# A mixture kernel on 8 cores: last expert in fp16 splits, earlier verdict of the convergence loop, moved low halves and filler matmuls

**Profile.** How to read it: one execution, slowest core, us unless ns; L and a number is a source line. 1 busy time by engine, 2 the same in 40 slices (tenths; PEclk the granted TensorE clock), 3 DMA queues, 4 the chain that set the end, 5 groups by cost and what they waited for, 6 DMA issues and landing times.

```text
span 202.9 us, 4423 instructions; the slowest of 8 cores (198.1 to 202.9 us)
## 1 busy us (share of the span) xinstructions
PE 174.8 (86%) x1360; PEld 135.9 (67%) x1360; DVE 167.7 (83%) x317; ACT 150.8 (74%) x287; POOL 9.4 (5%) x24
## 2 busy tenths in 40 slices
PE   0267999999986799878889999999999999996973
PEld 0245776678865587435678878888888888873332
DVE  0479979999898978999927887999999999966593
ACT  2089688876977758858776878998889788971661
POOL 6000000000000000000000700030000000000000
PEclk9999999999999699999999999999999999999999
DMA  4999996000790000000019984556000000000001
GB/s 130 258 290 344 313 344 226 0 5 0 236 381 6 2 3 2 0 3 0 0 48 396 310 305 191 207 210 207 0 6 0 3 0 0 3 0 0 0 2 52
DMA packets 4657, 22.74 MB, mean 112 GB/s; under 512 B 782, under 2 KB 1180, under 8 KB 2460
## 3 DMA queue, kind: packets, MB, share of 16 engines
q1 hardware_dynamic: 4636, 22.48, 32.7%
HBM read 22.21 MB, written 0.26 MB: 111 GB/s over the span
## 4 chain that ended last, share of the span: by engine, by line
PE 64%; DVE 13%; ACT 10%; issue 8%; DMA 3%; DVEq 1%; ACTq 0%
PE bank L355 19%; PE bank L634 18%; PE bank L649 10%; PE bank L654 5%; ACT room L849 5%; PE bank L667 3%; DMA head<-in_first 3%; PE bank L350 2%; DVE room L1279 1%; PE bank L437 1%; DVE room L1309 1%; DVE room L1622 1%; DVE main L1617 1%; ACT rough_room L800 1%; DVE pre_room L1254 1%
## 5 line engine op out<-in xcount | busy, mean ns | idle before, releaser
L355 PE MATMUL bank<-parts 128*128 128x256 f16 x228 | 33.7, 305 | 2.9 <-ACT parts L777 1.9
L634 PE MATMUL bank<-hT_hi,w_split_sb 128*128 128x256 f16 x224 | 33.4, 272 | 1.0 <-DVE hT_lo L1465 0.9
L849 ACT ACTIVATE room<-bank,vb_act 128x256 f32<-128x256 f32 x64 | 25.8, 478 | 10.4 <-PE bank L355 10.3
L355 PEld LDWEIGHTS bank<-parts 128*128 128x128 f16 x228 | 24.2, 108 | 8.5 <-issue 3.7
L981 ACT ACTIVATE room<-bank,b_sb 128x256 f32<-128x256 f32 x56 | 23.2, 464 | 5.1 <-PE bank L634 4.8
L634 PEld LDWEIGHTS bank<-hT_hi,w_split_sb 128*128 128x128 f16 x224 | 21.7, 98 | 4.1 <-issue 1.6
L649 PE MATMUL bank<-w_split_sb,room 128*128 128x256 f16 x192 | 22.9, 272 | 0.0
L634 PE MATMUL bank<-hT_lo,w_split_sb 128*128 128x256 f16 x112 | 21.2, 273 | 0.0
L649 PEld LDWEIGHTS bank<-w_split_sb,room 128*128 128x128 f16 x192 | 18.5, 98 | 2.8 <-issue 0.5
L1488 DVE SCALAR_TENSOR_TENSOR w_split_sb<-main,w_split_sb 128x1024 f16<-128x1024 f32 x16 | 19.2, 1218 | 1.1 <-ACT w_split_sb L973 0.9
L355 PE MATMUL bank<-state,parts 128*128 128x256 f16 x128 | 17.9, 272 | 0.3 <-issue 0.3
(11 more groups left out here) (197 smaller groups left out, 302.9 us busy)
## 6 DMA issues: line engine op xcount, KB each, us to landing
main<-in_w SPq DMA_DIRECT2D x10, 1024.0 KB, 11.0
head<-in_w SPq DMA_DIRECT2D x4, 1024.0 KB, 8.4
head<-in_first SPq DMA_DIRECT2D x4, 512.0 KB, 9.8
pre_room<-in_wgT SPq DMA_DIRECT2D x1, 1024.0 KB, 6.9
pre_room<-in_wuT SPq DMA_DIRECT2D x1, 1024.0 KB, 9.1
pre_room<-in_wdT SPq DMA_DIRECT2D x1, 1024.0 KB, 11.8
head<-in_first SPq DMA_DIRECT2D x1, 773.5 KB, 6.4
head<-in_first SPq DMA_DIRECT2D x2, 256.0 KB, 10.5
```

What stands on the lines that cost most here:

```text
L355: last = mm(half_of(bank, m), weights[:, gt, k, m * P:(m + 1) * P], values[:, k], start=(first and k + m == 0), stop=True, skip_group_chec ...
L634: last = mm(p_up[e % 2][half][:, f % 2 * TOK:(f % 2 + 1) * TOK], w1_part(e, part)[:, k, f * P:(f + 1) * P], states[:, k], start=(f % 2 + i ...
L849: last = A(values[:, SCANS[f"{p}{b}"] % 4, m], half_of(held(gt, b), m), func, bias=bias[:, gt * KD + m:gt * KD + m + 1], scale=scale)
```

**Timings so far.**

| what | value |
|---|---|
| time, median of 3 | 204.72 us (204.47 to 204.84) |
| profiled execution | 204.47 us, span of its slowest core (core 5) 202.9 us |
| spans of cores 0 to 7 | 200.2, 199.8, 198.5, 202.6, 198.1, 202.9, 199.1, 201.7 us |
| mean granted clock of cores 0 to 7 | 0.991, 1.000, 1.000, 0.998, 1.000, 0.992, 1.000, 0.992 |
| busy: TensorE, VectorE, ScalarE | 174.8, 167.7, 150.8 us |
| ScalarE sign pass of one weight matrix | 1.99 us |
| first matmuls of the feed-forward | 187.53 us |

**Task.**

```python
def step(h, xs):                                  # gated recurrence over 1024 steps, batch 2, width 256
    z = sigmoid(xzt + h @ U_z + vz); r = sigmoid(xrt + h @ U_r + vr)
    hh = tanh(xht + r * h @ U + vh)
    return (1 - z) * h + z * hh
h = scan(step)
# mixture: 14 experts 256 -> 512 -> 256, gelu, the two best per token by softmax(h @ gate_w.T)
x = x + clip(h + w0 * expert0(h) + w1 * expert1(h), -100, 100)
# modulated mix by cond, then a quantised feed-forward 256 -> 1024 -> 256
y = mix(x, cond)                                  # weight * cond, normalised by dnorm
gate = silu(q127(y) @ tern(w_gate).T); up = q127(y) @ tern(w_up).T
x = x + q127(gate * up) @ tern(w_down).T
```

**Change tried.** In the loop: the matmuls that feed the verdict move ahead of the last `add`, the verdict and the three limits ahead of VectorE's last scan; low halves of x move into the loop's start, one low half of a weight is made later in the body and one behind the loop; four filler matmuls are put ahead of one `add`. The load of expert 5 moves behind the loop. Expert 13 takes its `down` from fp16 splits, ordered so that each half of the tokens is finished by itself. After it, the third matrix's second rounding is made behind `x1`, the row scales of both halves are computed together, and the table of silu is loaded ahead of the last sign pass.

```diff
--- before.py
+++ after.py
@@
 TOL, FAR = 2.0 ** -20, 2.0 ** -13
 ROUND = 1.5 * 2.0 ** 23
 
-WHOLE = (0, NE - 1)
+WHOLE = (0,)
 
 F32, F16, BF16, I32 = mybir.dt.float32, mybir.dt.float16, mybir.dt.bfloat16, mybir.dt.int32
 ALU, ACT = mybir.AluOpType, mybir.ActivationFunctionType
@@
 
 
 
-        LATER = [(2, 0), (3, 0)] + [p for e in range(2, NE - 1) for p in ((e, 1), (e + 2, 0)) if p[0] < NE]
+        LATER = [(2, 0), (3, 0)] + [p for e in range(2, NE) for p in ((e, 1), (e + 2, 0)) if p[0] < NE]
         done_at = {p: i + 1 for i, p in enumerate(LATER)}
 
         block = ctx.enter_context(nc.Block())
@@
             for e in range(MAIN_SLOTS):
                 sp.dma_start(raw(e), a["w12"][e]).then_inc(ld_e[e], 16)
 
-            sp.wait_ge(s["x_lo_made"], NBL - 1)
+            sp.wait_ge(s["x_lo_made"], 2)
             sp.wait_ge(s["w_lo_made"], 3)
             sp.wait_ge(s["u_lo_made"], 3)
             sp.wait_ge(s["cond_made"], 3)
-            for e in range(MAIN_SLOTS, SLOTS):
+            for e in range(MAIN_SLOTS + 1, SLOTS):
                 sp.dma_start(raw(e), a["w12"][e]).then_inc(ld_e[e], 16)
             sp.wait_ge(s["loop_done"], 1)
+            sp.dma_start(raw(MAIN_SLOTS), a["w12"][MAIN_SLOTS]).then_inc(ld_e[MAIN_SLOTS], 16)
             sp.dma_start(l1_raw[:, 0], a["wgT"]).then_inc(s["ld_wg"], 16)
             sp.dma_start(l1_raw[:, 1], a["wuT"]).then_inc(s["ld_wu"], 16)
             sp.dma_start(l1_raw[:, 2], a["wdT"]).then_inc(s["ld_wd"], 16)
@@
                 add("F", R_, 0)
                 add("D", U_, 1)
                 add("F", Z_, 0)
+                pe.wait_ge(s["gates_made"], READ["RF0"])
+                unread(4, held(R_, 0))
                 add("F", U_, 0)
                 pe.wait_ge(s["q_s"], NBL * ROUGH + UPDATES["F0"])
                 project(U_, 2)
@@
                 add("F", U_, 2)
                 add("F", Z_, 3)
                 pe.wait_ge(s["gates_made"], READ["RF3"])
-                project(Z_, 0)
-                no_take()
-                add("F", U_, 3)
+                project(Z_, 0, (0, 1))
                 pe.wait_ge(s["moved_s"], 1)
                 pe.wait_ge(s["worst_s"], 1)
                 mm(p_flag[:, 1:2], ones[:], moved_3[:], start=True, stop=True, skip_group_check=True)
                 mm(p_flag[:, 0:1], ones[:], moved_5[:, 2:3], start=True, stop=True, skip_group_check=True).then_inc(s["flag_summed"], 1)
+                add("F", U_, 3)
+                project(Z_, 0, (2,))
+                no_take()
                 pe.wait_ge(s["hT_made"], 1)
                 pe.wait_ge(s["zt_s"], TURNS["F2"])
                 logits(0)
@@
                 pe.wait_ge(s["hid32_made"], 2 * e)
                 if e > 1:
                     pe.wait_ge(s["acc_made"], NT * (e - 1))
+                if e == NE - 1:
+                    for t in range(NT):
+                        for part, values in ((0, hid_hi), (1, hid_hi), (0, hid_lo)):
+                            for f in range(KF):
+                                if (part, values is hid_lo) == (0, True):
+                                    pe.wait_ge(s["hid_made"], e + f // 2)
+                                last = mm(p_dn(e, t), values[:, e % 2, f, t * P:(t + 1) * P], w2_part(e, part)[:, f],
+                                          start=(part + f == 0 and values is hid_hi), stop=(f == KF - 1 and values is hid_lo), skip_group_check=True)
+                        last.then_inc(s["dn_made"], 1)
+                    return
                 for t in range(NT):
                     for part in range(2):
                         for f in range(KF):
@@
             up(0, 0)
             up(0, 1)
             logits(1).then_inc(s["logits_made"], 1)
+            pe.wait_ge(s["second_low"], 1)
             up(1, 0)
             up(1, 1)
             for e in range(NE):
@@
                     mm(bank[:], w1_part(NE - 2, 0)[:, 0, 0:P], values, start=True, stop=True, skip_group_check=True)
 
             unread_wide(banks[5], 3)
-            pe.wait_ge(s["x_chain"], 3)
+            pe.wait_ge(s["x_chain"], NT)
             unread_wide(banks[5], 3)
             pe.wait_ge(s["wq_made"], 3)
             wq = [l1_q[:, i].rearrange("p (k c) -> p k c", k=KD) for i in range(2)]
@@
                 act.sem_inc(s["u_bf_made"], -2)
                 act.sem_inc(s["sums_made"], -len(SUMS))
                 act.sem_inc(s["early_states"], -2)
-                act.sem_inc(s["late_states"], -1)
                 next_limit(act, "limit_act", 1, bodies)
                 act.sem_inc(s["zt_s"], -len(TURNS))
 
@@
                 if e == 2:
                     act.wait_ge(s["gateT_made"], 1)
                     A(gateT, p_small[0:NE, P:P + TOK], ACT.Copy).then_inc(s["gateT_copied"], 1)
-                if e < NE - 1:
-                    high(e, 1)
+                high(e, 1)
                 if e + 2 < NE:
                     high(e + 2, 0)
                 if e == 4:
@@
                 if e == NE - 2:
                     sign(0)
             sign(1)
+
+            nc.scalar.preload_act_table_set("silu_and_others")
             sign(2)
 
-            nc.scalar.preload_act_table_set("silu_and_others")
-
-            act.wait_ge(s["x_chain"], 3 * NT)
+            act.wait_ge(s["x_chain"], NT + 2)
             act.wait_ge(s["pool_chain"], 6)
             A(xr[:, 1], p_mix[1][:, 0:D], ACT.Identity, bias=round_up[:], scale=x_scale[:, 1:2]).then_inc(s["xr_made"], 1)
             for t in range(NT):
@@
             rough_edge(FIRST - 1)
             scan16(FIRST - 1, "first_h")
             low_u(U_)
-            low_x(2)
 
 
             given = [0]
@@
             dve.reg_mov(bodies, MAX_BODIES)
             with dve.Fori(0, bodies):
                 update("E", 0)
-                early_low(0)
                 edge32("E", 0)
-                early_low(2)
+                low_x(2)
+                low_x(3)
                 take("E", 0)
                 update("E", 1)
                 scan("E", 0)
                 change("D", 0)
                 take("E", 1)
-                low_x(3)
                 edge32("D", 0)
                 edge32("E", 1)
                 update("D", 0)
@@
                 moved_last(0)
                 edge32("E", 2)
                 moved_first()
+                early_low(0)
                 update("F", 1)
                 take("E", 2)
                 update_change("F", 1)
@@
                 change("F", 3)
                 update_change("F", 2)
                 moved_last(1)
+                worst_change()
                 update("F", 3)
-                worst_change()
                 update_change("F", 3)
                 take("F", 2)
+                flag_sums()
+                flag_products()
                 scan("F", 2)
-                flag_sums()
+                verdict()
                 take("F", 3)
-                flag_products()
                 edge32("F", 3)
-                verdict()
-                scan("F", 3)
                 dve.wait_ge(s["flag_summed"], 2)
                 next_pass(0, "limit_pe")
                 next_pass(1, "limit_act")
                 next_pass(2, "limit_dve")
-                dve.wait_ge(s["limit_dve"], 1)
+                scan("F", 3)
+                dve.wait_ge(s["late_states"], 1)
                 V.tensor_scalar(hT_hi[:, :, 3 * OUT:4 * OUT], own_block(3), H_SCALE / 2, None, ALU.mult).then_inc(s["hT_low"], 1)
                 dve.wait_ge(s["hT_made"], 1)
                 V.tensor_tensor(hT_lo[:, :, 0:P], hT_all[:, :, 0:P], hT_hi[:, :, 0:P], ALU.subtract).then_inc(s["hT_low"], 1)
@@
                 V.tensor_tensor(hT_lo[:, :, P:TOK], hT_all[:, :, P:TOK], hT_hi[:, :, P:TOK], ALU.subtract).then_inc(s["hT_low"], 1)
                 dve.wait_ge(s["early_hi"], len(SPLITS))
                 dve.sem_inc(s["flag_summed"], -2)
+                dve.sem_inc(s["late_states"], -1)
                 dve.sem_inc(s["gates_made"], -len(READ))
                 dve.sem_inc(s["own"], -given[0])
                 dve.sem_inc(s["last_taken"], -len(ENDS))
@@
                 next_limit(dve, "limit_dve", 2, bodies)
 
             dve.sem_inc(s["loop_done"], 1)
+            low_after(2).then_inc(s["second_low"], 1)
 
             count = [0]
 
@@
                 if e > 1:
                     dve.wait_ge(s["dn_made"], NT * (e - 1))
                 V.tensor_tensor(hid_lo[:, e % 2], hid[e % 2], hid_hi[:, e % 2], ALU.subtract).then_inc(s["hid_made"], 1)
+
+            def hidden_low_half(e, half):
+                dve.wait_ge(s["hid32_made"], 2 * (e - 1) + half + 1)
+                dve.wait_ge(s["dn_made"], NT * (e - 1))
+                c = slice(2 * half, 2 * half + 2)
+                V.tensor_tensor(hid_lo[:, e % 2, c], hid[e % 2][:, c], hid_hi[:, e % 2, c], ALU.subtract).then_inc(s["hid_made"], 1)
 
             def low(e, which):
                 dve.wait_ge(s["hi_made"], done_at[e, which])
@@
                     dve.wait_ge(s["acc_made"], NT * (e - 1) + t + 1)
                     if e == 2:
```

(41 more changed lines are left out.)

**Forecast.** TensorE bounds the experts, the last scan the loop's end, a chain over three engines the rest. 204.7 - 0.7 - 0.1 + 1.5 - 0.4 = 205.0 us, 205.1 with a clock allowance; range 203.6 to 206.6 us.

**Outcome.** Change in run time: +1.7%.

The changed kernel takes 207.65 and 208.26 us where the kernel before takes 204.2 to 204.8 us: a ratio of 1.0166 (1.0128 to 1.0204), 3.4 us slower.

The account below looks back on a forecast made before the run.

Parts of the forecast that it names:

- The wait for w2's splits: Last expert: TensorE waits for w2's low half, ready near 179.75 us, instead of starting at 177.60; x1 2.3 us later.
- The clock behind the wait: After the longer TensorE pauses: a lower clock, a small allowance that takes 205.0 us to 205.1 us.
- The merged scales: After x1: the shorter chain of scales gives back 0.9 us, some of it eaten by ScalarE's late sign pass.
- The loop: Convergence loop: 0.7 us less from limits known before the last scan, 0.1 us from work moved away from its start.
- The verdict: Loop's end: with limits known before the last scan, TensorE's loop bookkeeping hides behind that scan; 0.7 us less.
- The fillers in the loop: Filler matmuls where this core's clock falls to 0.6 in the fourteenth slice; a gain of 0.4 us counted.

**Why the prediction was wrong.**

The prediction said slower, at 205.1 us with a range of 203.6 to 206.6 us; it took 207.65 and 208.26 us. The main cause is expert 13's down-projection from fp16 splits, whose high half stands behind a sign pass and the gelus in ScalarE's order: with this projection alone put back to fp32 the kernel took 203.7 to 205.4 us, a ratio of 1.0024 (0.9976 to 1.0072) in place of 1.0166. The direction and TensorE's wait were foreseen. Two terms of the sum failed: the lower clock behind that wait, put at 0.1 us, cost 1.3 us, and the loop, put at 0.8 us shorter, became 1.05 us longer on cores at full clock. Step by step:

- **The wait for w2's splits, right.** Forecast: ScalarE's high half, behind a sign pass and the gelus, ends near 178.5 us, the low half near 179.75 us, TensorE starts 2.2 us late, and x1 comes 2.3 us later. On the slowest core TensorE was idle for 2.37 us and started 2.54 us after the end of expert 12. With fillers in the wait, at full clock, x1 ended 7.49 us after expert 12 (176.44 to 183.93) in place of 5.20 us before (177.60 to 182.80): 2.3 us. With the high half made ahead of the gelus and the sign pass behind them, the wait went, the time was 202.8 to 203.6 us, and the ratio 0.9947 (0.9891 to 1.0003).
- **The clock behind the wait, the mis-sized term.** It was left as "a small allowance" of 0.1 us. On all eight cores of the changed kernel TensorE, idle for 2.4 us, dropped to the granted clock of 0.50 soon after, and on the slowest the last 14 matmuls took 3.14 us. With 10 filler matmuls in the wait, they took 1.71 us and the stretch from expert 12 to the feed-forward 11.86 us instead of 13.2: 1.3 us. With only a low half moved in the loop, the wait stayed, five of eight cores fell and three did not: 13.1 to 13.3 us against 11.9 to 12.1 us.
- **The merged scales, too large.** Forecast: 0.9 us given back, some of it eaten by the late sign pass. With expert 13 in fp32 but this part kept, the stretch went from 9.94 to 9.57 us: 0.4 us. The late sign pass is not shown to have eaten the rest. It does hold ScalarE's scaling of the second half, which starts 0.40 us after the scales are ready in place of 0.15 us, but the feed-forward's first matmul then waits for the first half. The 0.9 us itself was too much, and no run takes it apart further.
- **The loop, wrong in sign.** Forecast: 0.7 us less by the earlier verdict and 0.1 us less at the start. On cores that kept their clock the loop grew from 55.18 to 56.23 us. One cause had not been seen: a low half of a weight (1.22 us on VectorE) was moved ahead of update F1, where core 5 before shows VectorE waiting for 1.34 us. But core 5's TensorE was behind by its fallen clock, and VectorE waited for it. On core 3, at full clock, VectorE has no wait there. In the changed kernel the low half holds up update F1, and TensorE waits 1.01 us for it. With that low half back at the start the loop took 55.09 us, 1.14 us less, which is only 0.09 us under the kernel before: a wait later in the loop grew from 0.66 to 1.01 us and takes most of what the verdict gives; why it grew stays open. The rows, before the change on core 5 and then on core 3, and after it on core 4:

```profile
71.59 1.21 DVE L1331 TENSOR_REDUCE moved<-pre_room 128x1 f32<-128x1024 f16 x1
74.14 0.69 DVE L1254 SCALAR_TENSOR_TENSOR pre_room<-room 128x512 f32<-128x512 f32 x1 [1.34 <-ACT room L849]
```
```profile
72.25 1.21 DVE L1331 TENSOR_REDUCE moved<-pre_room 128x1 f32<-128x1024 f16 x1
73.38 0.68 DVE L1254 SCALAR_TENSOR_TENSOR pre_room<-room 128x512 f32<-128x512 f32 x1
```
```profile
72.42 1.21 DVE L1343 TENSOR_REDUCE moved<-pre_room 128x1 f32<-128x1024 f16 x1
...
73.55 1.22 DVE L1354 SCALAR_TENSOR_TENSOR w_split_sb<-main,w_split_sb 128x1024 f16<-128x1024 f32 x1
...
74.68 0.68 DVE L1266 SCALAR_TENSOR_TENSOR pre_room<-room 128x512 f32<-128x512 f32 x1
...
76.71 1.47 PE L356 MATMUL bank<-parts 128*128 128x256 f16 x12 [1.01 <-DVE pre_room L1284]
```

- **The verdict, half of the forecast.** Forecast: 0.7 us less, as TensorE's loop bookkeeping hides behind the last scan. Between the last scan's start and the first expert matmul 2.62 us became 2.01 us (99.67 to 102.29 on core 5 before, 100.61 to 102.62 on core 4 after). But the three limits now stand ahead of that scan and wait for TensorE's sum. From the last `add` of U to the first expert matmul 5.77 us (core 3 before) became 5.39 us (core 4 after): 0.4 us, not 0.7. TensorE's bookkeeping hides now, yet by the program it still waits for ScalarE's copy of the last states, which ends 0.25 us before the expert starts.
- **The fillers in the loop, right in kind.** They keep the clock full: none of 8 cores fell with them, 3 of 8 when they alone were left out. 0.4 us had been counted. On cores whose clock had fallen, the loop went from 56.8 to 56.2 us, a gain of 0.6 us; the late low half ate the other 1.05 us.

Sum: on a core at full clock before, +1.05 us (loop) +3.2 us (last expert: 2.3 for the wait, 1.3 for the clock, less 0.4 for the scales) -0.3 us (rest) gives +3.9 us; on a core with a fallen clock before, such as core 5, +2.3 us. (The 0.3 us behind the feed-forward's first matmul were not taken apart.) Measured between the slowest cores: +3.4 us, in which core 4 after also began its loop 0.95 us later than core 5 before (46.40 against 45.45). Such starts differ by some 4 us between the cores of both kernels, and the latest of the eight hardly moved (46.12 us before, 46.40 us after), so these 0.95 us are no effect of the change that a run shows. (-0.62 + 0.95 + 3.06 from expert 12's end to VectorE's last operation = 3.4.)

**What to carry to other kernels.**

A precision split costs its path, not its matmuls: follow the high half, the low half and the product through each engine's order before counting what the cheaper matmuls give, and put the high half ahead of work that nobody waits for. A wait in the profile is only room for more work if it is there on cores at full clock too; compare the same rows on a second core before filling it. A pause of TensorE ahead of dense work can be priced twice, once for itself and once for the matmuls behind it at half the clock (here 2.3 us with what stacked up behind it, and 1.3 us); fillers in it cost nothing here, and the better cure was to remove the pause.

**What the runs showed of the hardware.**

- The same pause of 2.4 us drew the lower clock on all eight cores in one execution of the changed kernel and in one without the fillers in the loop, and on five of eight where only the loop had become 1.1 us shorter. With fillers in the pause every core showed a granted clock of 1.000 over the whole execution. Three shorter pauses in the loop (0.8, 0.7 and 1.1 us) drew it on 3 of 8 cores in the kernel before and again on 3 of 8 in the changed kernel without its fillers there. The fall follows the engine's recent idleness but is not settled by the program alone.
- Cores with the same program repeat each other to 0.04 us over the 75.3 us of the experts, and to 0.04 us over the loop when their clock is full. Most of the spread between cores' spans is there before the loop, whose first matmul comes at 42.3 to 46.4 us. A part of it is there at the first matmul (6.8 to 9.2 us), which waits for the first inputs. Another part comes after it: before the change, five cores take 35.3 to 35.6 us from there to the loop and cores 3, 5 and 7 take 36.7 to 36.9 us. Between 20 and 22 us core 4 starts a matmul of 256 columns every 0.11 us and core 5 one every 0.21 us, the pace of the lower clock, although the clock row of the profile shows full there.
- VectorE's order is kept strictly: five operations that had nothing left to wait for stood behind the low half that had (the rounding, two low halves and two accumulations). The Trainium skill, "PSUM — Partial Sum Buffer", "Engine vs sequencer instructions", says that VectorE's queue is a strict FIFO; this trace agrees, with 2.81 us of idleness ahead of the low half.
